# Query, key and value products over 128 rows, five in place of six

### What does this kernel compute?

```python
# h: 32 images x 81 tokens (49 patches, 32 of text) x 192 features
h = concatenate([tokens(x), txt], axis=1)
h = h + attention(layernorm(h), L0_attn_w_qkv, ...)          # block 0: no gain, no shift
a = layernorm(h) 
h = h + ffn(a)           # its first half is a second attention, block 1:
#   n = layernorm(a, ln1_g, ln1_b); qkv = n @ qkv_w.T        # 192 -> 3 x 192, 12 heads of 16
#   a = a + proj(softmax(q k / 4) v); n2 = layernorm(a, ln2_g, ln2_b)
#   top 2 of 8 experts by n2 @ gate_w.T, each expert 192 -> 768 -> gelu -> 192
```

### What does the change do?

The 192 features are cut into 128 and 64 in place of 96 and 96. The second chunk holds its 64 features twice, in rows 0 to 63 and 64 to 127, in the weights and in `xn`. In `aT`, part 1 of the second chunk is the high part in the lower rows and the low part in the upper rows. One matmul over its 128 rows then gives high weight by high part and high weight by low part; the fifth (`k` of 64 rows) is low weight by high part. ScalarE writes `xn` in two activations, and VectorE writes part 1 of `aT` in two instructions, the second with a column of -1 and 0 as its scalar. The weights of 96 partitions have 128, and block 1's gain and shift come from a new tile, `affine_a`, loaded with the other routing constants.

```diff
-            w_qk = tmp("w_qk", [KC, BLOCKS, CHUNKS, 2, GROUPS, 128])
-            w_v = tmp("w_v", [KC, BLOCKS, CHUNKS, DIM])
+            w_qk = tmp("w_qk", [KX, BLOCKS, CHUNKS, 2, GROUPS, 128])
+            w_v = tmp("w_v", [KX, BLOCKS, CHUNKS, DIM])
...
+            def twice(columns):
+                return columns.rearrange("s (a d) -> s a d", a=2)
+
+            def again(columns):
+                return columns.unsqueeze(1).to_broadcast([SEQ, 2, TOP_K])
...
-                    nc.scalar.activation(xn[:, p], stream[:, i, :], ACT.Identity,
+                    nc.scalar.activation(xn[:, p, 0:KX], stream[:, i, 0:KX], ACT.Identity,
+                                         bias=nmr[:, p], scale=rstd[:, p])
+                    nc.scalar.activation(twice(xn[:, p, KX:]), again(stream[:, i, KX:]), ACT.Identity,
                                          bias=nmr[:, p], scale=rstd[:, p]).then_inc(xn_ready, 1)
...
                         dve.wait_ge(aT_hi_ready, n + 1)
-                        nc.vector.tensor_tensor(aT[:, p, 1], ps_a[0:KC, 0:CHUNKS * SEQ]
-                                                .rearrange("k (c s) -> k c s", c=CHUNKS),
-                                                aT[:, p, 0], ALU.subtract).then_inc(aT_ready, 1)
+                        nc.vector.tensor_tensor(aT[:, p, 1, 0], ps_a[0:KX, 0:SEQ], aT[:, p, 0, 0], ALU.subtract)
+                        stt(out=aT[:, p, 1, 1], in0=aT[:, p, 0, 1], scalar=slot_rows[:, 3:4], in1=ps_a[0:KX, SEQ:2 * SEQ],
+                            op0=ALU.mult, op1=ALU.add).then_inc(aT_ready, 1)
...
                         dve.wait_ge(aT_hi_ready, n + base + 1)
-                        nc.vector.tensor_tensor(aT[:, p, 1], a32[:, :], aT[:, p, 0], ALU.subtract).then_inc(aT_ready, 1)
+                        nc.vector.tensor_tensor(aT[:, p, 1, 0], a32[:, 0], aT[:, p, 0, 0], ALU.subtract)
+                        stt(out=aT[:, p, 1, 1], in0=aT[:, p, 0, 1], scalar=slot_rows[:, 3:4], in1=a32[:, 1],
+                            op0=ALU.mult, op1=ALU.add).then_inc(aT_ready, 1)
...
+            full = ((0, 0, 0, KX), (0, 1, 0, KX), (1, 0, 0, KX), (0, 1, 1, KX), (1, 0, 1, TOP_K))
...
-                            for i, (w, x, c) in enumerate(parts):
+                            for i, (w, x, c, k) in enumerate(full):
                                 last = pe.matmul(ps_q[:, (a * GROUPS + g) * SEQ:(a * GROUPS + g + 1) * SEQ],
-                                                 w_qk16[:, block, w, c, a, g, :], aT[:, p, x, c, :],
-                                                 start=(i == 0), stop=(i == len(parts) - 1))
+                                                 w_qk16[0:k, block, w, c, a, g, :], aT[0:k, p, x, c, :],
+                                                 start=(i == 0), stop=(i == len(full) - 1))
...
-                    for i, (x, w, c) in enumerate(parts):
-                        last = pe.matmul(ps_v[0:SEQ, 0:DIM], aT[:, p, x, c, :], w_v16[:, block, w, c, :],
-                                         start=(i == 0), stop=(i == len(parts) - 1))
+                    for i, (w, x, c, k) in enumerate(full):
+                        last = pe.matmul(ps_v[0:SEQ, 0:DIM], aT[0:k, p, x, c, :], w_v16[0:k, block, w, c, :],
+                                         start=(i == 0), stop=(i == len(full) - 1))
...
+    def doubled(w):
+
+        top = w[..., KX:, :]
+        return np.stack([w[..., 0:KX, :], np.concatenate([top, top], axis=-2)], axis=-2)
```

More of the change, by code:

```diff
@@ L66 @@
 CONSTS = 6
-ROUTE_LOADS = 11
+ROUTE_LOADS = 12
 SLOTS = 8
@@ L121, in build @@
         affine_x = sb("affine_x", [KX, 2, CHUNKS])
+        affine_a = sb("affine_a", [KX, 2, CHUNKS])
         lower = sb("lower", [KX, 1])
@@ L170, in build @@
             p_lo = tmp("p_lo", [SEQ, 2, ROWS, GROUPS, SEQ], F16)
-            xn = tmp("xn", [SEQ, 2, DIM])
-            w_qk16 = tmp("w_qk16", [KC, BLOCKS, 2, CHUNKS, 2, GROUPS, 128], F16)
-            w_v16 = tmp("w_v16", [KC, BLOCKS, 2, CHUNKS, DIM], F16)
+            xn = tmp("xn", [SEQ, 2, 2 * KX])
+            w_qk16 = tmp("w_qk16", [KX, BLOCKS, 2, CHUNKS, 2, GROUPS, 128], F16)
+            w_v16 = tmp("w_v16", [KX, BLOCKS, 2, CHUNKS, DIM], F16)
             w_p16 = tmp("w_p16", [KC + 1, BLOCKS, 2, CHUNKS, DIM], F16)
-            slot_rows = tmp("slot_rows", [128, 3])
+            slot_rows = tmp("slot_rows", [128, 4])
             bn_x = tmp("bn_x", [SEQ, 2, BN])
@@ L186, in build @@
             work_b = tmp("work_b", [SEQ, IMAGES, 1])
-            a32 = tmp("a32", [KC, CHUNKS, SEQ])
-            aT = tmp("aT", [KC, 2, 2, CHUNKS, SEQ], F16)
+            a32 = tmp("a32", [KX, CHUNKS, SEQ])
+            aT = tmp("aT", [KX, 2, 2, CHUNKS, SEQ], F16)
             hi = tmp("hi", [128, 2, 2, GROUPS, SEQ], F16)
@@ L485, in _ @@
                                ("region", region), ("dest", dest), ("padding", padding), ("jota", jota),
-                               ("affine_x", affine_x), ("lower", lower), ("b1", b1_in)):
+                               ("affine_x", affine_x), ("affine_a", affine_a), ("lower", lower), ("b1", b1_in)):
                 sp.dma_start(tile[:], t[name]).then_inc(route_in, 16)
@@ L733, in normalize @@
                     act.wait_ge(norm_ready, i + 1)
-                    nc.scalar.activation(xn[:, p], stream[:, i, :], ACT.Identity,
+                    nc.scalar.activation(xn[:, p, 0:KX], stream[:, i, 0:KX], ACT.Identity,
+                                         bias=nmr[:, p], scale=rstd[:, p])
+                    nc.scalar.activation(twice(xn[:, p, KX:]), again(stream[:, i, KX:]), ACT.Identity,
                                          bias=nmr[:, p], scale=rstd[:, p]).then_inc(xn_ready, 1)
                     return
-                nc.scalar.activation(xn[:, p], stream[:, i, :], ACT.Identity,
+                nc.scalar.activation(xn[:, p, 0:KX], stream[:, i, 0:KX], ACT.Identity,
+                                     bias=nmr2_b[:, i], scale=scale2_b[:, i])
+                nc.scalar.activation(twice(xn[:, p, KX:]), again(stream[:, i, KX:]), ACT.Identity,
                                      bias=nmr2_b[:, i], scale=scale2_b[:, i]).then_inc(xn_ready, 1)
@@ L747, in step @@
                     act.wait_ge(aT_ps, n + base + 1)
-                    src = ps_a[0:KC, 0:CHUNKS * SEQ].rearrange("k (c s) -> k c s", c=CHUNKS)
+                    src = ps_a[0:KX, 0:CHUNKS * SEQ].rearrange("k (c s) -> k c s", c=CHUNKS)
                     if block == 0:
@@ L753, in step @@
                             last = nc.scalar.activation(a32[:, c], src[:, c], ACT.Identity,
-                                                        bias=affine[:, 0, 1, c:c + 1], scale=affine[:, 0, 0, c:c + 1])
+                                                        bias=affine_a[:, 1, c:c + 1], scale=affine_a[:, 0, c:c + 1])
                         last.then_inc(a32_ready, 1)
@@ L1303, in step @@
                     for c in range(CHUNKS):
-                        last = pe.transpose(ps_a[0:KC, c * SEQ:(c + 1) * SEQ], xn[:, p, c * KC:(c + 1) * KC],
+                        last = pe.transpose(ps_a[0:KX, c * SEQ:(c + 1) * SEQ], xn[:, p, c * KX:(c + 1) * KX],
                                             ident[0:SEQ, 0:SEQ])
@@ L1551, in attention @@
         p[KC, 0] = np.asarray(b_proj)
-        return qk.reshape(CHUNKS, KC, 2, GROUPS, 128).transpose(1, 0, 2, 3, 4), chunked(w[2 * DIM:].T), p
+        return doubled(qk.reshape(DIM, -1)).reshape(KX, CHUNKS, 2, GROUPS, 128), doubled(w[2 * DIM:].T), p
     arrays = {"pix": pix, "pixT": pixT, "w_center": w_center, "w_halo": w_halo,
@@ L1572, in _inputs @@
     arrays["gate"] = with_bias(np.asarray(inputs["L0_ffn_gate_w"]).T, np.asarray(inputs["L0_ffn_gate_b"]))
-    def doubled(w):
-        top = w[..., KX:, :]
-        return np.stack([w[..., 0:KX, :], np.concatenate([top, top], axis=-2)], axis=-2)
     arrays["e1"] = doubled(np.asarray(inputs["L0_ffn_w1"]).swapaxes(1, 2))
@@ L1581, in _inputs @@
     arrays["affine_x"] = np.stack([doubled(np.asarray(inputs[f"L0_ffn_ln2_{x}"])[:, None])[..., 0] for x in "gb"], 1)
+    arrays["affine_a"] = np.stack([doubled(np.asarray(inputs[f"L0_ffn_ln1_{x}"])[:, None])[..., 0] for x in "gb"], 1)
     arrays["lower"] = -(np.arange(KX) >= TOP_K).astype(f)[:, None]
@@ L1595, in _inputs @@
     row = np.arange(128) % SLOT
-    arrays["slot_rows"] = np.stack([-(row >= HEAD).astype(f), (row < HEAD).astype(f), MAX_SCALE * (row == HEAD)], 1)\
+    arrays["slot_rows"] = np.stack([-(row >= HEAD).astype(f), (row < HEAD).astype(f), MAX_SCALE * (row == HEAD),
+                                    -(np.arange(KX) >= TOP_K).astype(f)], 1)\
         .astype(f)
```

### What does the profiler show before the change?

One profiled execution on the slowest core, in us unless ns is written; L12 is line 12 of the kernel. 1 busy time (PEld: TensorE's weight loads), 2 busy tenths in 40 slices (PEclk: granted clock), 3 DMA queues, 4 the chain that ended last, 5 costly groups with the idle time before them and its releaser, 6 DMA issues. The chain is left out here.

```text
span 1037.3 us, 28157 instructions
## 1 busy us (share of the span) xinstructions
PE 851.8 (82%) x9980; PEld 759.2 (73%) x9980; DVE 711.6 (69%) x2341; ACT 466.2 (45%) x919; POOL 449.5 (43%) x772
## 2 busy tenths in 40 slices
PE   7772888777879997888889988888984299999993
PEld 7771777666778886777778877777873288888883
DVE  6485676777676665567788788788877357666761
ACT  1140344533433333445555555555554155655562
POOL 1021534343344337254565565556456024444443
PEclk9995555556555555555555555555555599999997
DMA  8991031112100000000010010001002624444422
GB/s 273 238 203 36 2 118 53 53 65 94 53 0 0 0 0 1 10 2 7 11 34 10 10 32 11 10 11 32 10 11 58 173 33 67 70 69 67 69 28 27
DMA packets 42554, 53.23 MB, mean 51 GB/s; under 512 B 14138, under 2 KB 34685, under 8 KB 42461
## 3 DMA queue, kind: packets, MB, share of 16 engines
q1 hardware_dynamic: 29815, 41.24, 14.1%
q0 software_dynamic: 11136, 9.55, 6.6%
q10 hardware_dynamic: 1541, 1.62, 0.6%
HBM read 37.65 MB, written 13.50 MB: 49 GB/s over the span
## 5 line engine op out<-in xcount | busy, mean ns | idle before, releaser
L599 POOL TENSOR_TENSOR p_lo<-probs,p_hi 81x243 f16<-81x243 f32 x256 | 164.7, 674 | 177.3 <-ACT probs L767 176.4
L1332 PE MATMUL ps_q<-aT,w_qk 96*128 96x81 f16 x2304 | 169.5, 271 | 39.9 <-DVE aT L1022 26.2
L1332 PEld LDWEIGHTS ps_q<-aT,w_qk 96*128 96x128 f16 x2304 | 158.3, 145 | 52.2 <-DVE aT L1022 29.6
L678 POOL DMA_INDIRECT out<-ys,picked x56 | 86.8, 1549 | 138.3 <-ACT ys L839 127.0
L1392 PE MATMUL ps_q<-values,p_hi 81*81 81x33 f16 x768 | 110.2, 224 | 10.4 <-POOL p_lo L599 8.3
L1392 PEld LDWEIGHTS ps_q<-values,p_hi 81*81 81x81 f16 x768 | 105.9, 173 | 14.2 <-POOL p_lo L599 8.9
L1394 PE MATMUL ps_q<-values,p_lo 81*81 81x17 f16 x768 | 108.0, 211 | 0.0
L1394 PEld LDWEIGHTS ps_q<-values,p_lo 81*81 81x81 f16 x768 | 103.0, 174 | 0.0
L1209 DVE TENSOR_TENSOR hs<-h,hs 128x512 f16<-128x512 f32 x84 | 55.2, 681 | 63.0 <-ACT hs L830 63.0
L1455 PE MATMUL ps_s<-x_hi,w 128*128 128x256 f16 x336 | 85.8, 280 | 6.4 <-DVE x_both L1204 6.0
L1079 DVE TENSOR_REDUCE mpad<-ps_s 81x12 f32<-81x972 f32 x64 | 74.7, 1167 | 16.0 <-PE ps_s L1356 15.0
(11 more groups left out here) (230 smaller groups left out, 2100.8 us busy)
## 6 DMA issues: line engine op xcount, KB each, us to landing
pixT<-in_pixT SPq DMA_DIRECT2D x16, 392.0 KB, 9.9
w_whole<-in_e SPq DMA_DIRECT2D x8, 768.0 KB, 4.2
pix<-in_pix SPq DMA_DIRECT2D x16, 360.0 KB
picked<-routed SPq DMA_DIRECT2D x28, 194.0 KB, 2.8
w_whole<-in_e SPq DMA_DIRECT2D x8, 576.0 KB, 5.1
w_center<-in_w_center SPq DMA_DIRECT2D x5, 576.0 KB, 6.7
out<-stream SPq DMA_DIRECT2D x4, 486.0 KB
picked<-routed SPq DMA_DIRECT2D x28, 64.0 KB, 2.5
```

The source lines that it names most:

```text
L599: last = tt(p_lo[:, p, r], probs[:, r], p_hi[:, p, r], ALU.subtract)
L678: nc.gpsimd.indirect_dma_start(out=t["out"], out_offset=bass.IndirectOffsetOnAxis(ap=picked[:, u, s, 1:2].bitcast(U32), axis=0), in_=ys[:, ...
L1332: last = pe.matmul(ps_q[:, (a * GROUPS + g) * SEQ:(a * GROUPS + g + 1) * SEQ], w_qk16[:, block, w, c, a, g, :], aT[:, p, x, c, :], start=( ...
```

### How long did it take before?

| | |
|---|---|
| median of three runs | 1038.2 us |
| the profiled execution: its time, its span | 1039.33 us, 1037.3 us |
| PE, PEld busy over the span | 851.8 us, 759.2 us |
| DVE, ACT, POOL busy over the span | 711.6, 466.2, 449.5 us |
| DMA share from 0 to 80 us (embedding) | 0.88, at 232 GB/s |
| from 300 to 400 us (block 0, behind the splits): PE, DVE busy | 94.75, 67.11 us, granted clock 0.52 |
| from 600 to 700 us (block 1): PE, DVE busy | 87.52, 81.02 us, granted clock 0.55 |

### What was expected?

TensorE was taken to lead in block 0 behind the splits, ScalarE's split chain in the pairs, VectorE in block 1 with routing. The terms -6 - 1 + 4 - 2 + 2 = -3 us gave 1035.5 us, range 1029 to 1042.

### Did it help?

Run time went up by 6.4%.

The kernel with five products, four over 128 rows and one over 64, takes 1105.2 us (median of four runs, 1102.08 to 1105.97) against 1038.0 us: 1.0639 times the time before, 95% interval 1.0607 to 1.067, or 67 us more. The forecast was 1035.5 us.

A forecast was written before the change was run, and what follows sets the result against it.

The forecast's parts named there:

- the first: Queries, keys and values: removed matmuls priced at 0.07 us and 0.19 us each, at most 0.6 us of TensorE per image.
- the sum: Whole kernel: the terms -6 - 1 + 4 - 2 + 2 give -3 us.
- The price of TensorE's work: Queries, keys and values: fewer matmuls save at most 0.6 us of TensorE per image, 39 us over 64 images.
- Block 0 behind the splits: TensorE leads there; about 14 images gain 0.42 us each, less work outweighing a longer low part: -6 us.
- The eight pairs with a split: A pair gains 0.6 us in one image, loses 0.45 us in the other through ScalarE's longer chain: about -1 us.
- Block 1 with its routing: VectorE leads, so an earlier `hi` gains nothing; the extra instruction costs 0.15 us per image: +4 us over 27 images.
- The images ahead of the routing: Block 1: the first four or five images still gain, -2 us.
- The larger weights: Attention weights grow by a third, 0.5 MB more at the embedding's 232 GB/s: +2 us.
- The way to the slower side that was named: Two `xn` activations hold up block 0 everywhere, its gain gone and VectorE's cost in all images: about 1044 us.

### Why was the prediction wrong?

The main cause: in each group of five products, one product runs over 64 rows between products of 128, and TensorE waits on the way in and on the way out, 226 ns a group. An image has six such groups for queries and keys, and the stretch from the first query product to the projection took 3.40 us where it took 2.43 us before: 0.97 us over 64 images is 62 us, against 67 us measured. The values have one such group, and with five products they take as long as with six (1.09 and 1.10 us up to the scores). The rest was not taken apart; the longer low part of `aT` (0.14 us per image, 9 us) is one candidate. With the fifth product over 66 rows the kernel takes 1036.4 us, with 128 rows 1034.7 us, with 64 rows 1105.2 us.

The granted clock, lower in the changed kernel, is not the cause. Of the eleven images of block 0 behind the splits, nine ran wholly at the lower level (1.2 GHz) in the kernel before, and the first query product of each started 9.05 to 9.32 us ahead of the next one's. In the changed kernel all eleven did, 10.08 to 10.38 us apart; with 128 rows in the fifth product three did, 8.54 to 8.65 us apart. At one and the same clock an image is thus 1.0 us longer than before with the 64 rows, and some 0.6 us shorter with 128.

The step that failed is the first: the products removed were priced at the pace of the old ones (2.64/36 = 0.07 us each), with the five left at that pace. It holds only while all products of the group are of one kind. Nothing in the forecast asked what the new shape, 64 rows, does to its neighbours.

The trace of the kernel before had the price. This is its row by shape of the weight loads of the scores, whose 16-row products follow the values' 96-row products:

```profile
L1356 PEld LDWEIGHTS ps_s<-hi 16*81 16x81 f16 x768 | 17.4, 155 | 15.3 <-issue 13.3 <-ACT hi L771 0.5
```

13.3 us "from issue" belong to 52 of the 64 images, about 0.26 us each: the same figure that stands before the new 64-row load of the values. The expert stage of the same kernel mixes 128 and 66 rows with next to none of it: its 66-row loads have 4.0 us of idle time, 168 of them, against 3.8 us for as many 128-row loads beside them.

```profile
L1455 PEld LDWEIGHTS ps_s<-x_ones,w 66*128 x168 | 16.6, 99 | 4.0 <-issue 0.2
L1455 PEld LDWEIGHTS ps_s<-x_both,w 128*128 x168 | 16.6, 99 | 3.8 <-issue 0.2
```

The Trainium skill has a mechanism that fits: "TensorEngine Tiling (Array Packing)", section "Key Properties", says that changing the tiling mode drains TensorE, and its section "When to Use Tiling" pairs row tiling with a contraction of 64 or less. The traces agree with a step at 64 rows: 46.8 us of idle time before 384 loads of 64 rows, 0.0 us before 384 of 66 rows. That the wait is such a drain, no run here shows.

The other terms can be read from the kernel whose fifth product has 128 rows, since only the step is gone there. Its 1034.7 us is 3 us under the kernel before (1037.6 us, median of 19 runs), as the sum said (-3 us). That is luck, as the terms inside differ, here from one profiled execution of each:

- The price of TensorE's work: forecast at most 0.6 us per image, found 2.43 - 2.03 = 0.40 us for queries and keys, and 1.10 - 0.94 = 0.16 us for the values.
- Block 0 behind the splits: forecast 0.42 us gained per image (the forecast's own 0.6 less 0.15 makes 0.45), found 0.59 us (eleven images in 93.4 us against 99.9 us).
- The eight pairs with a split: forecast -1 us in all, found -3.0 us (167.6 against 170.6 us). The delay that was to keep this gain small did come: VectorE's wait for ScalarE's split rose from 3.5 to 8.9 us between 97 and 310 us. The four images ahead of the pairs lost 1.2 us, which no term had.
- Block 1 with its routing: forecast +0.15 us per image, found +0.34 us (24 images in 279.9 against 271.7 us). VectorE leads there, as forecast: over these images its busy time rose by 9.1 us (220.5 to 229.6 us) and its idle time did not. The second instruction of the low part is 3 us of that. The one that writes `chosen` in the routing, which the change does not touch, took 0.76 us in place of 0.41 us, 8.5 us in all; why is open, and some others got shorter. The images ahead of the routing gained 1.3 us (forecast 2).
- The larger weights: forecast +2 us, found nothing (the first query product starts at 96.7 against 97.0 us).
- The rest of that profile, the span behind the last query product, is 4.1 us shorter, which no term had. With it the two profiled spans differ by 5.7 us, the medians by 3 us, so terms of a few us are not firm.

The way to the slower side that was named, `xn` holding up all of block 0, did not come: with the step gone, block 0 fell by 8.4 us. In block 1 the lead of VectorE was expected to hide what TensorE does. It hid a part: over the 24 images with routing the changed kernel took 1.02 us more per image than the kernel before, the one with 128 rows 0.34 us more, so the step from 128 to 64 rows and back cost 0.68 us there, against 1.69 us in the eleven images of block 0 (a small part of both is clock). Over 31 images of block 1 the changed kernel lost 31 us.

### What carries over to other kernels?

Price a changed product with its neighbours: find in the trace a place where a short contraction follows a long one, and read the idle time "from issue" ahead of it. Where a contraction of 64 rows or fewer would stand among longer ones, pad it past 64 with zeros (two rows were enough here for a product of 64), or lay short ones of the same length side by side: with three of the six steps in the queries and keys taken away, 42 of the 70 us came back. Fewer matmuls are worth their pace only if the ones left keep it.

### What was not expected of the hardware?

Going from 128 to 64 rows put the next start at 203 to 205 ns and coming back at 178 ns, against 68 ns within a kind, while 128 to 66 rows costs nothing.

The step at 64 rows is not the only one. Behind the 64-row product of the values, the 16-row loads of the scores wait too, 0.17 us in each of the 64 images of the changed kernel:

```profile
L1370 PEld LDWEIGHTS ps_s<-hi 16*81 16x81 f16 x768 | 18.7, 167 | 10.9 <-issue 10.9
```

And the wait goes with the clock: in the kernel before, where 16 rows follow 96, it is 0.26 us in the 49 images that had 1.2 GHz there and 0.14 us in the ten that had 2.4 GHz; in the other five the clock changed just then.

The granted clock differed between the kernels. The windows of the kernel before, of the changed one, and of the one with 128 rows in the fifth product (start:end, length, busy us with instructions of PE, PEld, DVE, ACT, POOL, then granted clock, DMA share, GB/s):

```profile
100.00:410.00 310.00, 258.97 (x3549) 230.44 (x3547) 213.64 (x626) 124.49 (x203) 130.06 (x255) 0.54 0.10 37
410.00:770.00 360.00, 313.96 (x3935) 278.46 (x3935) 277.70 (x1063) 191.84 (x422) 196.38 (x399) 0.53 0.05 14
```

```profile
100.00:410.00 310.00, 268.92 (x2967) 203.06 (x2966) 195.78 (x590) 122.66 (x211) 109.71 (x223) 0.50 0.11 37
410.00:770.00 360.00, 324.64 (x3445) 253.31 (x3448) 256.65 (x962) 179.18 (x398) 179.70 (x360) 0.50 0.04 11
```

```profile
100.00:410.00 310.00, 227.40 (x3377) 198.06 (x3371) 222.99 (x667) 136.60 (x239) 134.82 (x263) 0.62 0.10 37
410.00:770.00 360.00, 286.27 (x3680) 247.86 (x3680) 286.63 (x1095) 200.97 (x451) 192.58 (x393) 0.59 0.05 14
```

0.50 is the lower of its two levels, 1.2 GHz. TensorE was busiest in the kernel with the lowest clock: 269 of the 310 us of the first window, against 259 before and 227 with 128 rows in the fifth product. Before, the clock rose to 2.4 GHz for 16 short stretches of 3.4 us between 90 and 830 us; in the changed kernel it never did there, and with 128 rows in the fifth product it did 42 times. So some of the difference between these kernels is clock, on top of the waits. It is small: in block 0 behind the splits of the kernel before, the two images with such a stretch took 8.67 and 8.83 us, 0.2 to 0.4 us less than the shortest of the other nine, so the 16 stretches are worth some 6 us at most by an estimate from these two.
